# A Mamba and mixture-of-experts block on eight cores: chunks of 256 tokens instead of 512, one scan step per slot, and the scan's input product in PSUM

## Chip, cores and metric

One Trainium2 chip, all 8 NeuronCores. Each core computes one row of the batch (1024 tokens of 256 features), with the same program and no traffic between cores. The metric is the device time in microseconds of the slowest core, the median of several executions.

## What is computed

The reference, cut to what matters for one batch row (x is 1024 x 256):

```python
mod = silu(c) @ wmod                      # six rows of 256: sa, ca, ga, sb, cb, gb
h = layernorm(x) * (1 + ca) + sa
# Mamba part
x_ssm, x_gate = split(h @ W_in + b_in, 2)
xc = silu(causal_depthwise_conv4(x_ssm))
B, C = split(xc @ W_bc + b_bc, 2)         # 16 states
dt = softplus(xc @ W_dt + b_dt)
for t in range(1024):                     # state: 256 x 16
    state = state * exp(dt[t] * A) + (dt[t] * xc[t])[:, None] * B[t][None, :]
    y[t] = (state * C[t]).sum(-1) + xc[t] * D
out = (y * silu(x_gate)) @ W_out + b_out
x = x + ga * layernorm_affine(out + h)
# feed-forward part
h = layernorm(x) * (1 + cb) + sb
xn = layernorm_affine(h)
abel = gelu(xn @ aw1 + ab1) @ aw2 + ab2                    # 256 -> 1024 -> 256
w = softmax of the two largest of 6 router logits, else 0
moe = sum_e w[e] * (gelu(xn @ ew1[e] + eb1[e]) @ ew2[e] + eb2[e])   # 256 -> 512 -> 256
nonabel = moe @ expm(g0) @ expm(g1) @ expm(g2) @ expm(g3)
gate = sigmoid([abel, nonabel] @ gc_w + gc_b)
x = x + gb * (h + abel * (1 - gate) + nonabel * gate)
```

## The kernel before

The 1024 tokens are cut into NC = 2 chunks of CH = 512. Features lie on the 128 partitions in KD = 2 halves k, tokens along the free dimension. The 16 states of the scan are handled one after the other: a step is one state n of one chunk. In a step

- TensorE spreads row n of B and of C over all partitions, one matmul of 512 columns each, into the ring of three PSUM banks `bcp` (`spread`, L657);
- ScalarE has written exp(dt * A[n]) into one of RING = 6 places of `ring` (`decay`, L948);
- VectorE multiplies `dtx` by the B bank into `u`, which lies in SBUF (L1462, one instruction for each k), scans `ring` and `u` over the 512 tokens (L1476, one for each k, starting from `state` in the second chunk), keeps the last column in `state` (L1484, first chunk alone), and multiplies both halves by the C bank (L1488);
- GpSimd (POOL) adds the result to `y`, half 0 as soon as the product is there (L561) and half 1 only when the first scan of the next step is done (L565).

The core lines of a step on VectorE:

```python
V_.tensor_tensor(u[:, k, :], dtx[:, k, :], bcp[(2 * n) % 3][:], ALU.mult).then_inc(s_dbx, 1)
...
V_.tensor_tensor_scan(place[:, k, :], place[:, k, :], u[:, k, :],
                      0.0 if sc == 0 else state[:, n, k:k + 1], ALU.mult, ALU.add).then_inc(s_scan, 1)
...
V_.tensor_tensor(place, place, bcp[(2 * n + 1) % 3][:].unsqueeze(1).to_broadcast([P, KD, CH]),
                 ALU.mult).then_inc(s_hc, 1)
```

All engines walk through the same list of slots, `for slot in range(SLOT0, SLOT1)`; slots 0 to 31 hold one scan step each, and slots -16 to -1 come ahead of the first. `at(slot)` says what else runs in a slot. The front of a chunk (layer norm, input projection, convolution taps L1245, silu L1258, dt, B and C) runs in the 16 slots ahead of its scan; its back (gating, output projection, the normalisations of `back`, L1119 and L1291 to L1315) in the slots 0 to 3 behind it; its feed-forward part in 16 slots that begin 4 slots behind the scan's end. So the slots 36 to 51 hold the feed-forward part of the second chunk alone.

In the feed-forward part a slot of the kind `hidden` makes four 128x512 tiles of the hidden layer (six fp16 matmuls of 512 columns each, L758, since weights and inputs are split into a high and a low half), which ScalarE evicts twice by Gelu (L1028, L1029), and whose low half POOL (L497) or VectorE (L1352) forms. A slot of the kind `second` makes the outputs of 128 tokens in the banks `ep` (L777, L781), and VectorE adds each into `na` (L1369) or `ab`.

Besides, the four matrix exponentials (`exp_unit`, products L626 and transposes L621, 14 rounds of 4 matrices; VectorE takes rounds 1 to 4, ScalarE the others) fill the slots -14 to 17, and 16 weight pieces of 512 KB are loaded into `xr` and split (ScalarE L917 and L919, POOL L577) up to slot 15. `xr` is then loaded with x again. `mod_rows` (L603) broadcasts four of the modulation rows in slot -8. Small projections share one PSUM bank, `misc`, in an order written out by hand (`MISC`): each waits until the last one has been evicted.

Every place where an instruction of one engine waits for another is a semaphore wait in program order; nothing is scheduled at run time.

Of the kernel before, what the change touches and what calls it, by code (L numbers as in the profile page):

```python
# [13 lines left out]
def build_adaln_mamba_moe(nc, a, out):  # L14
# [3 lines left out]

# [6 lines left out]
    CH = 512  # L28
# [5 lines left out]
    MT = MA + NE * ME  # L34
    NOUT = NT + NE * NT
    D1 = D + 1
    RING = 6
# [5 lines left out]
    PIECES = 2 * MT // ME  # L43
    FFN0 = 4
    SLOT0, SLOT1 = -NS, NS * (NC + 1) + FFN0
    assert KD == 2 and NT == 4 and NS == 16 and ME == 4 and MA == 8 and NC == 2 and NROT == 4

    ctx = ExitStack()
    with ctx:
# [6 lines left out]
        def sem(name):  # L56
# [24 lines left out]
        d_skip = sb("d_skip", [P, KD])  # L81
# [16 lines left out]
        rows = sb("rows", [P, 5, D])  # L98


        ring = sb("ring", [P, RING, KD, CH])
        u = sb("u", [P, KD, CH])
        xin = sb("xin", [P, NT, D])
        xr = sb("xr", [P, NC, NT, D])
        res = sb("res", [P, NT, D])
        h1h = sb("h1h", [P, NC, KD, CH], f16)
        h1l = sb("h1l", [P, NC, KD, CH], f16)
# [4 lines left out]
        bcs = sb("bcs", [P, NC, CH], bf16)  # L112
        bcf = xin[:, 0:2, :].rearrange("p t d -> p (t d)")
        dt = sb("dt", [P, KD, CH])
        dtx = sb("dtx", [P, KD, CH])
        xnT = sb("xnT", [P, KD, CH])
        xnh = sb("xnh", [P, KD, CH], f16)
        xnl = sb("xnl", [P, KD, CH], f16)
        hid = sb("hid", [P, 2, ME, CH])
        hidh = hid[:, 0, :, :].bitcast(f16).rearrange("p m (l c) -> p (m l) c", l=2).rearrange("p (j m) c -> p j m c", j=2)  # L120
        hidl = hid[:, 1, :, :].bitcast(f16).rearrange("p m (l c) -> p (m l) c", l=2).rearrange("p (j m) c -> p j m c", j=2)
        full = sb("full", [P, FULL, CH])
        ab = sb("ab", [P, NT, D1])
        na = sb("na", [P, NT, D])
        y = sb("y", [P, KD, CH])
        state = sb("state", [P, NS, KD])
# [3 lines left out]
        rk, rk2 = [th[:, k, 0:NT * NE * NE].rearrange("p (t i j) -> p t i j", t=NT, i=NE) for k in range(KD)]  # L130
        rsum = sb("rsum", [P, NT, NE])
        wE = sb("wE", [P, NT, NE])

        dts = [dt, xs[:, :, 0:CH]]
        wT = dt[0:NE, 0, 0:CH]
        eb2r = dt[0:NE, 1, 0:D]
        zs = sb("zs", [P, NT, 1])
        gt = sb("gt", [P, NT, 1])

        ring_flat = ring[:, :, :, :].rearrange("p r k c -> p (r k c)")  # L140
        nr = [ring_flat[:, i * NT * D1:(i + 1) * NT * D1].rearrange("p (t d) -> p t d", t=NT) for i in range(NC)]
        naT = [ring_flat[:, 4 * KD * CH + i * D:4 * KD * CH + (i + 1) * D].rearrange("p (k c) -> p k c", k=KD)
               for i in range(2)]

        bcp = [pb(f"bcp{i}") for i in range(3)]
# [290 lines left out]
        def _(g):  # L436
# [70 lines left out]
            for slot in range(SLOT0, SLOT1):  # L507
                n, f, sc, b, m, q = at(slot)
                if slot == -7:
                    mod_rows()  # L510
# [1047 lines left out]
```

## Time and profile before

| | us |
|---|---|
| time, median of 3 runs | 497.34 (496.78 to 499.66) |
| the profiled execution | 496.99 |
| its span on the slowest core (core 0) | 494.9 |
| spans of the other cores | 485.7 to 493.3 |
| busy: TensorE / VectorE / ScalarE / GpSimd | 358.7 / 370.0 / 244.6 / 233.9 |
| DMA, mean over the span | 35 GB/s, 17.46 MB |

The profiled execution took 2.1 us more than its span, and it is 0.35 us below the median. Busy time is a mean over stages that have different limits, so the table by itself names no bound: the stages have to be looked at one by one.

### The profile page before, as it was taken

To read this page: it belongs to the slowest core of one execution; us is meant where nothing else is said; L and a number is where in the kernel's file an instruction comes from. 1 tells how busy PE (TensorE), PEld (TensorE's weight loads), DVE (VectorE), ACT (ScalarE), POOL (GpSimd) and SP (SyncE) were. 2 spreads that over 40 slices of the span, in tenths; PEclk is the share of its full clock that TensorE was granted. 3 is DMA by queue.
4 is the path that set the end of the run, shared out by engine and by line. 5 is a ranking of instruction groups with operands and counts; after the bars stand their busy time and mean duration, and the time that the engine had idled before them with its cause. 6 is when DMAs were issued, how large, how long until landed. Compare 5 with 4: busy or idle time off the path is not lost.

```text
span 494.9 us, 5646 instructions; the slowest of 8 cores (485.7 to 494.9 us)
## 1 busy us (share of the span) xinstructions
PE 358.7 (72%) x1879; PEld 236.6 (48%) x1896; DVE 370.0 (75%) x537; ACT 244.6 (49%) x395; POOL 233.9 (47%) x205
## 2 busy tenths in 40 slices
PE   0939474536756667587467989888767889999995
PEld 0725353423545426465233737354545557576573
DVE  2355999999999999999997899999593352223235
ACT  1452950542884469523636667653222482625432
POOL 2002624375666566667278368497254141303113
PEclk9998877767987879599797999999896999999998
DMA  6892121121212110020000000000000000000001
GB/s 174 241 157 7 44 85 42 42 85 40 88 43 71 58 44 0 1 85 0 1 0 0 3 0 1 1 1 1 1 1 0 1 18 27 0 2 1 0 1 42
DMA packets 22904, 17.46 MB, mean 35 GB/s; under 512 B 9686, under 2 KB 20060, under 8 KB 22876
## 3 DMA queue, kind: packets, MB, share of 16 engines
q1 hardware_dynamic: 20700, 15.01, 11.3%
q10 hardware_dynamic: 2176, 2.10, 1.6%
q8 instruction: 15, 0.25, 0.2%
q14 instruction: 13, 0.11, 0.1%
HBM read 16.05 MB, written 1.05 MB: 35 GB/s over the span
## 4 chain that ended last, share of the span: by engine, by line
PE 24%; DVE 18%; issue 8%; POOL 4%; ACT 4%; DVEq 0%; ACTq 0%; POOLq 0%
PE hp L758 8%; PE ep L777 8%; DVE ring L1476 5%; PE ep L781 4%; POOL hid L497 2%; ACT hid L1029 2%; DVE st_b L1119 2%; DVE u L1462 1%; PE misc L681 1%; POOL y L565 1%; DVE ring L1488 1%; DVE na L1369 1%; DVE y L1340 1%; PE bcp L802 1%; DVE res L1308 1%
## 5 line engine op out<-in xcount | busy, mean ns | idle before, releaser
L497 POOL TENSOR_TENSOR hid<-full,hid 128x512 f16<-128x512 f32 x40 | 51.2, 1295 | 72.4 <-ACT hid L1029 72.4
L1028 ACT ACTIVATE full<-hp,b 128x512 f32<-128x512 f32 x64 | 44.0, 688 | 81.2 <-PE hp L758 64.8
L565 POOL TENSOR_TENSOR y<-y,ring 128x512 f32<-128x512 f32 x29 | 37.3, 1287 | 83.4 <-DVE ring L1476 83.4
L777 PE MATMUL ep<-weh,hid 128*128 128x256 f16 x192 | 46.9, 282 | 9.6 <-DVE na L1369 9.4
L561 POOL TENSOR_TENSOR y<-y,ring 128x512 f32<-128x512 f32 x29 | 48.7, 1678 | 10.1 <-DVE ring L1488 9.6
L1476 DVE TENSOR_TENSOR_SCAN ring<-ring,state,u 128x512 f32<-128x512 f32 x32 | 49.8, 1561 | 0.0
L657 PE MATMUL bcp<-bcs,sel 128*128 128x512 bf16 x47 | 20.2, 447 | 40.1 <-DVE u L1462 21.8
L1352 DVE TENSOR_TENSOR hid<-full,hid 128x512 f16<-128x512 f32 x24 | 18.7, 778 | 39.7 <-ACT hid L1029 39.7
L758 PE MATMUL hp<-xnh,w1h 128*128 128x512 f16 x128 | 39.7, 392 | 11.3 <-ACT hid L1029 10.6
L777 PE MATMUL ep<-wel,hid 128*128 128x256 f16 x192 | 46.7, 281 | 0.0
L1476 DVE TENSOR_TENSOR_SCAN ring<-ring,u 128x512 f32<-128x512 f32 x32 | 46.0, 1477 | 0.0
L1369 DVE SCALAR_TENSOR_TENSOR na<-ep,wE,na 128x256 f32<-128x256 f32 x48 | 22.5, 478 | 30.9 <-PE ep L781 30.9
L1029 ACT ACTIVATE hid<-hp,b 128x512 f16<-128x512 f32 x64 | 43.5, 680 | 0.0
L626 PE MATMUL hp<-hid 128*128 128x256 f32 x128 | 39.0, 468 | 4.6 <-DVE hid L1191 3.5
L1462 DVE TENSOR_TENSOR u<-dtx,bcp 128x512 f32<-128x512 f32 x64 | 40.9, 679 | 0.2
L758 PE MATMUL hp<-xnl,w1h 128*128 128x512 f16 x128 | 39.0, 387 | 1.1 <-DVE xnl L1348 1.1
L1488 DVE TENSOR_TENSOR ring<-ring,bcp 128x1024 f32<-128x1024 f32 x32 | 39.0, 1219 | 0.8
L758 PE MATMUL hp<-xnh,w1l 128*128 128x512 f16 x128 | 39.5, 391 | 0.0
L626 PEld LDWEIGHTS hp<-hid 128*128 128x128 f32 x128 | 30.7, 243 | 11.5 <-issue 4.7
L657 PEld LDWEIGHTS bcp<-bcs,sel 128*128 128x128 bf16 x64 | 6.5, 103 | 50.1 <-DVE u L1462 20.4
L781 PE MATMUL ep<-weh,hid 128*128 128x256 f16 x192 | 30.1, 282 | 0.0
L777 PEld LDWEIGHTS ep<-weh,hid 128*128 128x128 f16 x192 | 19.4, 101 | 15.9 <-DVE na L1369 11.9
(256 smaller groups left out, 810.6 us busy)
## 6 DMA issues: line engine op xcount, KB each, us to landing
xr<-in_L_ffn_ew_dram SPq DMA_DIRECT2D x12, 512.0 KB, 3.5
xr<-in_L_ffn_aw_dram SPq DMA_DIRECT2D x4, 512.0 KB, 7.1
xin<-in_L_attn_x_dram SPq DMA_DIRECT2D x2, 512.0 KB, 4.4
ring<-in_L_wmod_dram SPq DMA_DIRECT2D x1, 1024.0 KB, 12.2
xr<-in_L_attn_x_dram SPq DMA_DIRECT2D x2, 512.0 KB, 3.8
out_dram<-ring SPq DMA_DIRECT2D x8, 128.0 KB, 1.7
hid<-in_L_ffn_gens_dram ACTq DMA_DIRECT2D x2, 256.0 KB, 4.7
hid<-in_gens_t_dram ACTq DMA_DIRECT2D x2, 256.0 KB, 7.3
```

Of the source, the lines that this page charges most:

```text
L497: G.tensor_tensor(hidl[:, h // ME % 2, h % ME, :], full[:, h % FULL, :], hidh[:, h // ME % 2, h % ME, :], ALU.subtract).then_inc(s_hlo_p, 1)
L561: G.tensor_tensor(y[:, 0, :], y[:, 0, :], ring[:, PLACE[sc][n], 0, :], ALU.add)
L565: G.tensor_tensor(y[:, 1, :], y[:, 1, :], ring[:, PLACE[sc][n], 1, :], ALU.add).then_inc(s_y, 1)
L626: last = M(ex_bank[i][:, mm * D:(mm + 1) * D], xm(i, lhsT)[:, k, mm * P:(mm + 1) * P], xm(i, rhs)[:, k, :], start=(k == 0), stop=(k == KD ...
L758: last = M(hp[h % 2][:], wpart[:, k, ms], xpart[:, k, :], start=(i == 0), stop=(i == 5))
L777: M(bank, hs(hidh, kk), wpart[:, w0 + kk, :], start=(kk == 0 and wpart is hi_w), stop=False)
L781: last = M(bank, hs(hidl, kk), hi_w[:, w0 + kk, :], start=False, stop=(kk == nk - 1))
L1028: A(full[:, h % FULL, :], hp[h % 2][:], ACT.Gelu, bias=b1[:, h:h + 1], scale=1.0 / WS)
L1029: A(hidh[:, j % 2, mm, :], hp[h % 2][:], ACT.Gelu, bias=b1[:, h:h + 1], scale=1.0 / WS)\
L1462: V_.tensor_tensor(u[:, k, :], dtx[:, k, :], bcp[(2 * n) % 3][:], ALU.mult).then_inc(s_dbx, 1)
L1476: V_.tensor_tensor_scan(place[:, k, :], place[:, k, :], u[:, k, :], 0.0 if sc == 0 else state[:, n, k:k + 1], ALU.mult, ALU.add).then_inc( ...
L1488: V_.tensor_tensor(place, place, bcp[(2 * n + 1) % 3][:].unsqueeze(1).to_broadcast([P, KD, CH]), ALU.mult).then_inc(s_hc, 1)
```

## The change

The kernel is written anew in most of its parts; the arithmetic stays the same.

- Chunks of CH = 256 tokens, four of them; a slot still holds one scan step, now of 256 tokens, so slots 0 to 63 scan. SLOT1 is 88. Every operation of front, back and step covers 256 tokens instead of 512, and many that were issued once for each half k are one instruction over both halves.
- The product `dtx` * B of both halves is one instruction, and its result lies in a PSUM bank of its own, `u_bank`, not in SBUF. The rows of B and C of a step share one bank (2 x 256 columns), two such banks alternate.
- The ring has 12 places of 256 tokens, used in turn; decays are made 4 steps ahead in the first chunk and up to about 8 later.
- POOL adds a step's result to `y` in one instruction for both halves, right behind the product with C, without the wait for the next scan.
- The feed-forward part of a chunk takes 16 slots as before, but of 256 tokens each: 4 slots hidden, 4 second, 4 hidden, 4 second. Two hidden tiles of 256 columns share a bank and are evicted by four Gelus of 256 columns. POOL makes three quarters of the low halves (half of them in the last chunk).
- Turning, rotation and mixing of every chunk come 16 slots behind its feed-forward part, through the bank `misc`.
- The exponentials have 8 units ahead of slot 0 and then 3 in each of the slots 0 to 15; the weight pieces have a staging buffer `stg` of their own and are spread up to slot 31; x is loaded once, into `xr`.
- The loads of `wmod` and of the rows ln_g and ln_b are issued ahead of W_dt and W_bc; ScalarE's queue loads c first and the eight matrices only behind the first modulation columns. `mod_rows` is moved to slot -12.

The diff, cut to the lines that the prediction speaks of:

```diff
-    CH = 512
+    CH = 256
...
-    RING = 6
+    RING = 12
...
-    SLOT0, SLOT1 = -NS, NS * (NC + 1) + FFN0
+    SLOT0, SLOT1 = -NS, NS * (NC + 1) + FFN0 + 4
...
-        u = sb("u", [P, KD, CH])
...
-        bcp = [pb(f"bcp{i}") for i in range(3)]
+        bc_bank = [pb(f"bc_bank{i}") for i in range(2)]
+        u_bank = pb("u_bank")
...
-        for slot, count in [(-14, 1), (-13, 1), (-12, 1), (-11, 1), (-6, 1), (-5, 1), (-4, 2)] \
-                + [(slot, 3) for slot in range(10)] + [(10, 1), (12, 1), (13, 4), (14, 4), (15, 4), (17, 4)]:
+        for slot, count in [(-11, 1), (-10, 1), (-9, 1), (-6, 1), (-5, 1), (-4, 2), (-3, 1)] \
+                + [(slot, 3) for slot in range(NS)]:
...
+        PIECE_SLOTS = [-7, -6, 3, 6, 9, 12, 15, 17, 19, 21, 23, 25, 26, 28, 29, 31]
...
-                    if i < NS * NC - 1:
-                        G.tensor_tensor(y[:, 0, :], y[:, 0, :], ring[:, PLACE[sc][n], 0, :], ALU.add)
-                        if n < NS - 1:
-
-                            g.wait_ge(s_scan, 2 * i + 4)
-                        G.tensor_tensor(y[:, 1, :], y[:, 1, :], ring[:, PLACE[sc][n], 1, :], ALU.add).then_inc(s_y, 1)
+                    G.tensor_tensor(y[:, sc % 2, :, :], y[:, sc % 2, :, :], place(i), ALU.add).then_inc(s_y, 1)
...
+                wait(pe, s_hc, g - 1)
+                for j in range(2):
+                    last = M(bc_bank[g % 2][:, j * CH:(j + 1) * CH], sel[:, j * NS + n:j * NS + n + 1].to_broadcast([P, P]),
+                             bcs[:, c % 2, :], start=True, stop=True)
...
+                for tile in range(2):
+                    h = ME * j + 2 * half + tile
+                    src = hp[half][:, tile * CH:(tile + 1) * CH]
+                    A(full[:, p % FULL, tile, :], src, ACT.Gelu, bias=b1[:, h:h + 1], scale=1.0 / WS)
+                    last = A(hidh[:, j % 4, 2 * half + tile, :], src, ACT.Gelu, bias=b1[:, h:h + 1], scale=1.0 / WS)
...
+            def step(g, between):
+                c, n = divmod(g, NS)
+                p, bank = place(g), bc_bank[g % 2]
+                v.wait_ge(s_bb, g + 1)
+                if n == 0:
+                    v.wait_ge(s_dtx, c + 1)
+                wait(v, s_scan, 2 * g)
+                V_.tensor_tensor(two(u_bank), dtx[:, c % 2, :, :], bank[:, 0:CH].unsqueeze(1).to_broadcast([P, KD, CH]),
+                                 ALU.mult).then_inc(s_dbx, 1)
+                for k in range(KD):
+                    v.wait_ge(s_dA, 2 * g + k + 1)
+                    v.wait_ge(s_dbx, g + 1)
+                    V_.tensor_tensor_scan(p[:, k, :], p[:, k, :], u_bank[:, k * CH:(k + 1) * CH],
+                                          0.0 if c == 0 else state[:, n, k:k + 1], ALU.mult, ALU.add).then_inc(s_scan, 1)
+                    if k == 0:
+                        between()
+                v.wait_ge(s_scan, 2 * g + 2)
+                if c + 1 < NC:
+                    V_.tensor_copy(state[:, n, :], p[:, :, CH - 1]).then_inc(s_tail, 1)
+                    v.wait_ge(s_tail, g + 1)
+                V_.tensor_tensor(p, p, bank[:, CH:2 * CH].unsqueeze(1).to_broadcast([P, KD, CH]), ALU.mult).then_inc(s_hc, 1)
```

## Rows read from the trace of the kernel before

**Rows 1.** Stages: start:end, length, busy PE, PEld, DVE, ACT, POOL, clock, DMA, GB/s

```profile
0.00:64.20 64.20, 35.65 (x122) 23.93 (x123) 33.79 (x61) 30.70 (x47) 14.35 (x34) 0.90 0.57 131
64.20:205.10 140.90, 83.22 (x312) 58.35 (x318) 138.98 (x151) 78.54 (x113) 78.08 (x49) 0.79 0.15 48
205.10:341.40 136.30, 108.36 (x620) 68.61 (x630) 128.77 (x174) 69.86 (x117) 90.56 (x70) 0.94 0.03 9
341.40:386.20 44.80, 32.63 (x181) 20.61 (x178) 29.89 (x62) 12.63 (x20) 21.61 (x23) 0.85 0.00 1
386.20:485.70 99.50, 95.80 (x637) 63.33 (x638) 32.23 (x75) 50.09 (x91) 24.38 (x24) 1.00 0.02 6
```

**Rows 2.** Groups by form, the scan step's instructions: busy us, mean ns, idle before

```profile
L1476 DVE TENSOR_TENSOR_SCAN ring<-ring,state,u 128x512 f32<-128x512 f32 x32 | 49.8, 1561 | 0.0
L1476 DVE TENSOR_TENSOR_SCAN ring<-ring,u 128x512 f32<-128x512 f32 x32 | 46.0, 1477 | 0.0
L1462 DVE TENSOR_TENSOR u<-dtx,bcp 128x512 f32<-128x512 f32 x64 | 40.9, 679 | 0.2
L1488 DVE TENSOR_TENSOR ring<-ring,bcp 128x1024 f32<-128x1024 f32 x32 | 39.0, 1219 | 0.8
```

**Rows 3.** Single lines: duration in ns, smallest/median/largest

```profile
L1476 DVE TENSOR_TENSOR_SCAN ring<-ring,u x32: 1193/1218/3081, 65.4 to 201.4; 128x512 f32<-128x512 f32 x32
L1462 DVE TENSOR_TENSOR u<-dtx,bcp x64: 654/680/689, 64.2 to 335.4; 128x512 f32<-128x512 f32 x64
L1352 DVE TENSOR_TENSOR hid<-full,hid x24: 658/693/1577, 250.6 to 473.4; 128x512 f16<-128x512 f32 x24
L1245 DVE SCALAR_TENSOR_TENSOR xc<-xs,conv_w,xc x12: 751/752/2679, 26.2 to 141.8; 128x512 f32<-128x512 f32 x12
```

**Rows 4.** Timeline of VectorE, one step that nothing disturbs

```profile
113.06 1.27 DVE L1462 TENSOR_TENSOR u<-dtx,bcp 128x512 f32<-128x512 f32 x2
114.25 2.33 DVE L1476 TENSOR_TENSOR_SCAN ring<-ring,u 128x512 f32<-128x512 f32 x2
116.61 0.17 DVE L1484 COPY state<-ring 128x2 f32<-128x2 f32 x1
116.82 1.22 DVE L1488 TENSOR_TENSOR ring<-ring,bcp 128x1024 f32<-128x1024 f32 x1
117.96 0.68 DVE L1198 SCALAR_TENSOR_TENSOR hid<-hp,hid 128x512 f32<-128x512 f32 x1
```

**Rows 5.** Groups by form, other work that shares the scan's stage

```profile
L1245 DVE SCALAR_TENSOR_TENSOR xc<-xs,conv_w,xc 128x512 f32<-128x512 f32 x12 | 14.5, 1217 | 2.8 <-ACT xc L955 2.5
L1369 DVE SCALAR_TENSOR_TENSOR na<-ep,wE,na 128x256 f32<-128x256 f32 x48 | 22.5, 478 | 30.9 <-PE ep L781 30.9
L561 POOL TENSOR_TENSOR y<-y,ring 128x512 f32<-128x512 f32 x29 | 48.7, 1678 | 10.1 <-DVE ring L1488 9.6
L497 POOL TENSOR_TENSOR hid<-full,hid 128x512 f16<-128x512 f32 x40 | 51.2, 1295 | 72.4 <-ACT hid L1029 72.4
```

**Rows 6.** Timeline, TensorE ahead of the first scan

```profile
37.31 5.84 PE L603 MATMUL bcp<-ring 128*128 128x512 f32 x8 [7.09 <-DMA sg<-in_L_attn_ln_b_dram]
```

**Rows 7.** Timeline, three units of the exponentials on TensorE

```profile
188.91 1.89 PE L626 MATMUL ep<-ab 128*128 128x256 f32 x8
190.64 1.89 PE L626 MATMUL ep<-na 128*128 128x256 f32 x8
193.67 0.60 PE L621 MATMUL ep<-ident,ab 128*128 128x128 f32 x4
```

**Rows 8.** Chain that ended last, behind the last scan: start, us, what

```profile
341.48 4.41 DVE y L1340 x2
386.24 1.90 PE hp L758 x8
449.09 2.76 PE hp L758 x12
```

**Rows 9.** Groups by form, the Gelu eviction on ScalarE

```profile
L1028 ACT ACTIVATE full<-hp,b 128x512 f32<-128x512 f32 x64 | 44.0, 688 | 81.2 <-PE hp L758 64.8 <-POOL hid L497 9.2 <-DVE hid L1352 4.9
```

More of the change, by code:

```diff
@@ L545, in _ @@
-                for h in lows_here:
-                    hidden_low(m, h)
-                if n == 13 and f == 1:
-                    for k in range(KD):
-                        g.wait_ge(s_sp, 2 * f + 2)
-                        G.tensor_tensor(dts[f][:, k, :], dts[f][:, k, :], th[:, k, :], ALU.add).then_inc(s_dt, 1)
-                if sc is not None and not (b == 0 and n < 2):
+                if slot == -NS:
+                    rstd(mv_f, rs_f, s_f_stat, 4, s_f_rstd, 0)
+                if n == 12 and ff is not None:
+                    rstd(mv_f, rs_f, s_f_stat, 4 * ff + 4, s_f_rstd, 2 * ff)
@@ L554, in _ @@
+                j = hidden_at(m, q)
+                if j is not None and not low_by_v(m, 2 * j):
+                    hidden_low(m, 2 * j)
+                if sc is not None:
                     i = NS * sc + n
@@ new lines, in _ @@
+                for pj in pieces_at(slot):
+                    if low_piece_by_v(pj):
+                        continue
+                    g.wait_ge(s_hi, pj + 1)
+                    hi_w, lo_w = piece_target(pj)
+                    G.tensor_tensor(lo_w, stage(pj), hi_w, ALU.subtract).then_inc(s_lo, 1)
+                if (n == 11 and f is not None):
+                    y_start(f)
+                if n == 4 and b is not None:
+                    g.wait_ge(s_b_hat, NT * b + 2)
+                    G.tensor_tensor(res[:], res[:], row(4), ALU.mult).then_inc(s_base, 1)
+                    g.wait_ge(s_base, 2 * b + 1)
+                    G.tensor_tensor(xr[:, b, :, :], xr[:, b, :, :], res[:], ALU.add).then_inc(s_base, 1)
@@ new lines, in second, with feed_forward @@
+                if part != 0:
+                    wait_lows(pe, m, 2 * j0 + nk // 2)
+                    for kk in range(nk):
+                        last = M(bank, hs(hidl, kk), hi_w[:, w0 + kk, :], start=False, stop=(kk == nk - 1))
+                    last.then_inc(s_eo, 1)
+            def feed_forward(m, q, half):
+                j = hidden_at(m, q)
+                if j is not None:
+                    hidden(m, j, half)
+                for o, at_half in outputs_at(m, q):
+                    if at_half is None:
+                        second(m, o, half)
+                    elif at_half == half:
+                        second(m, o, None)
```

1249 lines of the change are left out of this document (548 added, 701 removed).

## Prediction

> **What bounds the kernel now.** The page's busy shares hide the answer, so I first cut the span into stages [rows 1]. Ahead of the first scan step (0 to 64.2 us) nothing is full: DMA and a chain of single operations. From 64.2 to 341.4 the 32 scan steps run, and VectorE is busy 139.0 of 140.9 and 128.8 of 136.3 us: it is the bound, with only 9.4 us idle in 277.2. From 341.4 to 386.2 the chain of the second chunk's back runs, TensorE busy 32.6 of 44.8. From 386.2 to 485.7 TensorE alone works on the second chunk's feed-forward part (95.8 of 99.5, clock 1.00) while VectorE has 32 us to do; 9.2 us of gating and output end the span. The two big engines so take turns: 277 us of VectorE, 144 us of TensorE.
>
> Next, what VectorE does with its 277 us. The step that nothing disturbs takes 4.90 us from its first product to the next instruction [rows 4]; 32 of them are 157. The scans have a smallest time of 1.19 us and a median of 1.22, but means of 1.48 and 1.56, and a largest of 3.08 [rows 2, 3]. The products L1462 and L1488, with one operand in PSUM, never vary (654 to 689 ns). So instructions with two SBUF operands are held up while GpSimd works, and those with one in PSUM are not. The scans lose about 17.6 us by it (32 x 0.26 + 32 x 0.29, the second against 1.27 for the form with a state). The taps L1245 have a mean of 1.22 us; half of them, those ahead of slot 0, take the smallest time of 0.75, so the other six lose 5.5 together [rows 3, 5]. Summed over all forms in this way, collisions cost 38 us of the stage, 17.6 in scans, 21 elsewhere. Free of them and of idle time the stage would be 277.2 - 9.4 - 38.6 = about 229.
>
> **The change, part by part.**
>
> *Ahead of slot 0.* Now TensorE's `mod_rows` waits for the ln_b row until 37.3 and takes 5.8 us, and the projections for dt stand behind it, so dt is late [rows 6]. With that load issued earlier it lands by about 22 us by the same latency, and the front has half the tokens: h by 20, taps done by 28, `mod_rows` by 28, dt by 40. Then VectorE has the two first weight pieces (3.7 and 4.6 us, as now) and 3 us of exponentials. ScalarE's eight load issues (0.5 us each) now stand ahead of its first eviction and cost 4 us of it. First product at 53.5 instead of 64.2; between 50 and 58.
>
> *The step on VectorE.* The intercept of a product is 2 x 679 - 1219 = 139 ns, by L1462 and L1488 [rows 2]. A scan over 256 tokens is then 0.139 + (1.22 - 0.139)/2 = 0.68, 0.74 with a state; bounds 0.61 (half) and 1.22 (all fixed), and I take the intercept of the products because 139 ns is fixed in each operation that I can check. A step is 0.68 + 2 x 0.68 + 0.17 + 0.68 with the small overlaps of [rows 4]: 2.80 us in the first chunk, 2.92 in the next two, 2.72 in the last (no copy). Sixteen each, 44.8 + 93.4 + 43.5 = 181.8 us against 157 now: halving the tokens costs 25 us.
>
> A scan that reads one operand from PSUM, and a product written to PSUM, are in no row. The nearest are the products with one PSUM operand: 679 ns, where L1352 with two SBUF operands takes 658 at its smallest and 693 in the median [rows 3]. So I take 0, with -0.02 to +0.07 us for each scan, -3 to +9 us in all. The Trainium skill, "VectorE: DVE Perf Modes", section "The TRN2 errata", has 58 fixed cycles for an SBUF source and 120 for one in PSUM: by that an estimate of 65 ns more for each of 128 scans, 8 us. The trace speaks against a difference.
>
> *What else VectorE does in slots 0 to 63.* A 256-wide operation costs 0.42 to 0.48 us (L1369 in [rows 5]), two halves together 0.68. A front is 8.3 us (six taps 3.1, silu, dtx, gate and the split of B and C 3.4, statistics and hat 1.8), a back 9.0. Feed-forward per chunk: 14 outputs at 0.41, router 2.5, input 0.7, four low halves 2.8, mixing 2.2. The exponentials are 17 us, all in slots 1 to 5. By chunk of scan:
> - slots 0 to 15: 44.8 + 8.3 + 17 = 70.1
> - 16 to 31: 46.7 + 8.3 + 0.7 + 9.0 + 8.5 = 73.2 (six of the 14 outputs, no mixing)
> - 32 to 47: 46.7 + 8.3 + 0.7 + 9.0 + 13.9 = 78.6
> - 48 to 63: 43.5 + 0.7 + 0.7 + 9.0 + 13.9 = 67.8
>
> Sum 289.7, against 229 now. Of the 61 us more, 25 are the steps, the rest is feed-forward and back work that used to lie behind the last scan.
>
> *Collisions.* Scans read only one SBUF operand and should be free of them: 17.6 us gone. But GpSimd's add now begins right behind the product with C, just where taps, silu, gate or back begin. Outside the scans I count 72 operations with two SBUF operands now, 0.3 us lost by each; afterwards about 116 and 48 state copies: 38 us, between 15 and 55. The gain from moving the product to PSUM is thus eaten by the greater number of others.
>
> *TensorE in the same slots.* In slots 20 to 63 it has 24 matmuls of 256 columns per slot. Twelve of 512 take 2.6 us [rows 8], so these take 2.6, with small ones 3.4, against 4.6 to 4.9 for VectorE: covered. In slots 0 to 15 it has 24 products at 1.73 and 24 transposes at up to 0.60 [rows 7], 56 us, and 12 others: 68 us at full clock against 70 + 16 of collisions on VectorE. The clock was 0.79 there [rows 1]; the lighter slots 6 to 15 may be TensorE's: 4 us, between 0 and 15.
>
> *New waits on VectorE.* In slot 3 of each back it waits for GpSimd's rstd, which is queued behind the add of slot 2 and a low half (1.2 us each, [rows 5]): 3 us; in slot 1 for the output projection: 1 us. Behind that wait stand the step, and so the scan. Four times 3.5 = 14 us, between 8 and 25.
>
> *Spread of B and C, ring of 12, later pieces.* Two matmuls of 256 columns replace two of 512, made a slot ahead; places come free 12 steps later; a piece needs 2.1 us of ScalarE in slots of 4.9, where eight Gelus take 3.0: covered, else up to 1 us for each of five slots. Outputs leave as 256 KB at once: 0.
>
> *Behind the last scan.* Now 153.5 us. The back chain, from L1340 (4.4 us) to the first hidden matmul at 386.24 [rows 8], is 44.8. For 256 tokens: add 1.4, gate 0.8, projection 2.5, residual 0.85, three rounds of statistics and rstd 7.3, normalisations 6.3, outputs taken in between 1.5, transposes and eviction 3, hops 1.9: 25.5. The feed-forward part of 256 tokens: the eight second slots 21.0; a hidden pair needs 1.3 us of TensorE but four Gelus of ScalarE. One of 512 takes 0.69 and follows at 0.59 [rows 9]; of 256 then 0.37, so 1.46 for a pair: ScalarE is the bound there, 24.2 for both halves, and 5.5 for misc work. 50.7 together. Turn, rotation, mixing for two tiles in series behind it: 13. Sum 89.2, between 82 and 98: 64 us less than now.
>
> **The sum.** 53.5 + 289.7 + 38 + 14 + 4 + 89.2 = 488.4 us span; 2.1 around it, 490.5, against 497.0 for the profiled execution before: -6.5, -1.3%. The median of before lies 0.35 above that, so **490.5 us** is left as it is.
>
> It is a small difference of large terms: -10.7 ahead, -64 behind, +68 in the scan stage. The point of balance is at 5.50 us for each of the 64 slots; I forecast 5.40.
>
> **Rivals.**
> 1. *Few collisions.* GpSimd has gaps and the few microseconds of VectorE's other work seldom meet it; 20 instead of 38, waits 8: about 466. For it: idle times of GpSimd are long in [rows 5] (72 and 10 us ahead of two groups). Against: the add now starts just when that work does.
> 2. *The short slot shows every hand-over.* Slots shrink from 8.7 to 5.4 us, but the chains VectorE to GpSimd to VectorE, and ScalarE to TensorE to ScalarE, keep their lengths. With 0.4 us more in each of 64 slots: 516, slower. It decides from 0.10 us a slot on. For it: 9.4 us idle already at 8.7 us a slot. Against: operations are queued a slot ahead.
> 3. *TensorE is the bound of slots 0 to 15.* At the half clock its 68 us are over 100: +15, 505. For it: clock 0.79. Against: it is given more work at a time.
> 4. *The product in PSUM doesn't free the scans*, by 0.26 us for each of 128: +33, 524. Against: L1462 and L1488 never vary.
> 5. *PSUM costs each scan 65 ns.* +8: 498.
>
> **How the numbers follow.** Forecast 0.45 (its own range 480 to 500), rival 1 0.20, rival 2 0.15, rival 3 0.10, rival 4 0.04, rival 5 0.06. A measurement of this kernel tells about 1% from no change, 492.4 to 502.3. Faster: 0.27 of the forecast's 0.45, and rival 1, 0.47, rounded up for the low end of rival 5: 0.48. Same: 0.15 + 0.05 + part of 3: 0.24. Slower: 0.28. The range from 470 to 514 leaves out the edges of 1, 2 and 4.
>
> **What would show it.** First product near 53.5; the last product with C near 399; scans of 0.66 to 0.76 us without long ones; taps that still vary; VectorE busy over 93% from the one to the other; tail near 89, Gelus of 256 every 0.37. The prediction is wrong if a slot takes more than 5.5 us, by waits of VectorE for GpSimd or TensorE, or if the tail isn't below 98.

## The result and the profile after

| | before | after |
|---|---|---|
| time, median | 497.06 us (4 runs, 495.46 to 499.66) | 545.97 us (4 runs, 543.11 to 553.86) |
| ratio | 1 | 1.0969, 95% interval 1.0909 to 1.1028 |
| the profiled execution | 496.99 | 547.52 |
| its span on the slowest core (core 0 in both) | 494.9 | 546.0 |

The change makes the kernel slower by 9.7%. The forecast was 490.5 with a range from 470 to 514: wrong in sign and outside its range. In some executions of either kernel the cores of one die show a lower granted clock and take longer; the ratios leave these executions out, the medians don't.

First the stages, as in [rows 1], from the windows of the changed kernel, core 0 (start:end, length, busy PE, PEld, DVE, ACT, POOL, clock, DMA, GB/s). The four middle rows are the four chunks of scan steps.

```profile
0.00:57.90 57.90, 32.02 (x128) 25.03 (x129) 27.40 (x56) 23.21 (x47) 10.48 (x35) 0.96 0.65 151
57.90:150.50 92.60, 69.28 (x342) 57.14 (x341) 80.75 (x129) 50.70 (x100) 33.58 (x24) 0.89 0.07 23
150.50:262.60 112.10, 72.01 (x438) 53.98 (x436) 93.94 (x150) 76.72 (x157) 65.69 (x50) 0.85 0.12 38
262.60:365.10 102.50, 72.68 (x502) 55.64 (x502) 87.45 (x155) 63.70 (x144) 51.09 (x44) 0.82 0.01 3
365.10:456.30 91.20, 75.14 (x493) 56.25 (x494) 76.83 (x128) 46.22 (x111) 43.72 (x39) 0.76 0.01 4
456.30:546.00 89.70, 69.99 (x520) 55.20 (x517) 33.22 (x78) 35.33 (x87) 24.20 (x23) 0.88 0.02 7
...
57.90:456.30 398.40, 289.11 (x1773) 223.01 (x1772) 338.98 (x558) 237.34 (x510) 194.08 (x156) 0.83 0.06 18
```

The ends are near the plan: the first product comes 6.3 us earlier on core 0, and the tail (all that lies behind the last product with C) is 89.7 instead of 153.5 us. Core 0 flatters the first of these: over the eight cores the first product lies between 54.3 and 65.5 us before (mean 59.7) and between 51.6 and 57.9 after (mean 55.4). The scan stage loses more than both give: 398.4 us, or 6.22 a slot of 256 tokens, against 277.2, or 8.66 a slot of 512. VectorE is busy 339.0 of it and idle 59.4; before it was idle for 9.4. TensorE is busy 289 of 398, GpSimd 194. The clock has a part in it, a small one: core 0 has 0.83 over the stage, and core 4, with 0.87, takes 396.2 us, 55.6 of them idle.

Next the step itself. Durations of single lines of VectorE in the changed kernel (ns, smallest/median/largest), to be held against [rows 3]:

```profile
L1294 DVE TENSOR_TENSOR_SCAN ring<-ring,state,u_bank x96: 712/735/749, 151.3 to 454.8; 128x256 f32<-128x256 f32 x96
L1294 DVE TENSOR_TENSOR_SCAN ring<-ring,u_bank x32: 660/675/689, 58.7 to 149.0; 128x256 f32<-128x256 f32 x32
L1289 DVE TENSOR_TENSOR u_bank<-dtx,bc_bank x64: 675/685/697, 57.9 to 453.4; 128x512 f32<-128x512 f32 x64
L1121 DVE SCALAR_TENSOR_TENSOR xc<-xs,conv_w,xc x24: 477/485/2374, 29.4 to 307.8; 128x256 f32<-128x256 f32 x24
L1300 DVE COPY state<-ring x48: 169/170/1637, 60.0 to 364.3; 128x2 f32<-128x2 f32 x48
```

The scans take 0.675 and 0.735 us (forecast 0.68 and 0.74), and none is long any more. Taps and state copies, which touch SBUF alone, still reach 2.4 and 1.6 us: the collisions with GpSimd, by which an instruction of VectorE takes longer than its smallest time, have left the scans and stay with the rest.

Last, what VectorE waits for in the 398 us (total, times, longest):

```profile
DVE ab L1205 <- PE ep L743: 11.0, 3, 4.1
DVE u_bank L1289 <- PE bc_bank L604: 8.2, 4, 5.6
DVE xb L1181 <- POOL rs_b L458: 7.6, 3, 3.4
DVE hid L1198 <- ACT hid L955: 6.9, 4, 3.1
DVE res L1150 <- PE misc L657: 4.6, 3, 2.8
DVE xn L1192 <- ACT xnT L913: 2.7, 2, 1.8
DVE na L1214 <- PE ep L743: 2.6, 4, 1.1
```

With 2.6 us in two smaller rows that is 46 us in 25 waits, nearly all for results that another engine makes out of VectorE's own. The other 13 us are hops of 0.03 to 0.11 us between VectorE's own dependent instructions, some 10 of them inside the scan steps.

One wait of the largest row shows how a wait is made. TensorE of the changed kernel (start us, us, what, idle before), and VectorE behind it:

```profile
329.88 0.58 PE L675 MATMUL misc<-ident,wE 128*6 128x128 f32 x2 [5.62 <-DVE wE L1264]
330.26 0.42 PE L739 MATMUL ep<-wah,hid 128*128 128x257 f16 x1
330.47 0.42 PE L739 MATMUL ep<-wal,hid 128*128 128x257 f16 x1
...
333.79 0.31 PE L627 MATMUL misc<-h1h,w_inl 128*128 128x256 f16 x1
333.92 0.31 PE L627 MATMUL misc<-h1h,w_inh 128*128 128x256 f16 x1
```

```profile
332.39 0.69 DVE L1302 TENSOR_TENSOR ring<-ring,bc_bank 128x512 f32<-128x512 f32 x1
336.51 0.43 DVE L1205 SCALAR_TENSOR_TENSOR ab<-ep,ab_bc 128x257 f32<-128x257 f32 x1 [3.43 <-PE ep L743]
```

TensorE stands 5.6 us at the transposes of the router weights, which VectorE finishes only at the end of its slot. Of the output's 24 matmuls the first 16 then start 0.21 us apart, at the lower of the two clocks; 12 of the input projection come in between, and these and the last eight start 0.13 us apart (clock 0.81 in that stretch). So the output is 3.4 us late for VectorE's next slot, and the step is queued behind that output. (In the run with the router's transposes later, below, the same matmuls follow at 0.11.) A window of the same trace has the clock: 0.50 right behind the standstill.

```profile
330.20:333.60 3.40, 3.40 (x18) 2.37 (x16) 2.71 (x5) 1.97 (x5) 0.44 (x1) 0.50 0.00 0
```

### The profile page after: what moved, and what is told of

Same layout as the page of the kernel before. It is cut to its first block, busy times and chain, and to the rows that moved or that the text cites. A ratio compares the mean times of both kernels' runs of the same rounds, so it can differ in the third digit from the quotient of the medians.

```text
span 546.0 us, 7215 instructions; the slowest of 8 cores (529.1 to 546.0 us)
## 1 busy us (share of the span) xinstructions
PE 391.1 (72%) x2416; PEld 303.3 (56%) x2416; DVE 399.6 (73%) x690; ACT 295.9 (54%) x642; POOL 228.8 (42%) x214
## 4 chain that ended last, share of the span: by engine, by line
DVE 34%; PE 32%; issue 15%; ACT 11%; POOL 4%; ACTq 2%; DMA 1%; DVEq 0%; POOLq 0%; SPq 0%
PE ep L739 5%; DVE ring L1294 5%; PE hp L719 4%; DVE u_bank L1289 4%; PE hp L577 3%; DVE xc L1121 3%; PE ep L743 2%; PE ep L577 2%; DVE ring L1302 2%; PE misc L653 2%; ACT hid L955 2%; DVE na L1214 2%; PE misc L627 2%; DVE state L1300 1%; POOL y L518 1%
## 5 line engine op out<-in xcount | busy, mean ns | idle before, releaser
L719 PE MATMUL hp<-xn,w1h 128*128 128x256 f16 x512 | 94.7, 299 | 2.9 <-ACT xnT L913 1.3
L954 ACT ACTIVATE full<-hp,b 128x256 f32<-128x256 f32 x128 | 61.1, 477 | 39.9 <-PE hp L719 38.9
L1294 DVE TENSOR_TENSOR_SCAN ring<-ring,state,u_bank 128x256 f32<-128x256 f32 x96 | 66.9, 733 | 5.0
L604 PE MATMUL bc_bank<-bcs,sel 128*128 128x256 bf16 x128 | 27.8, 305 | 52.6 <-DVE ring L1302 52.5
L719 PEld LDWEIGHTS hp<-xn,w1h 128*128 128x128 f16 x512 | 53.0, 107 | 18.2 <-ACT hid L955 4.7
L955 ACT ACTIVATE hid<-hp,b 128x256 f16<-128x256 f32 x128 | 61.4, 479 | 0.0
L719 PE MATMUL hp<-xn,w1l 128*128 128x256 f16 x256 | 54.4, 298 | 0.0
L863 ACT ACTIVATE ring<-dts,neg_a 128x256 f32<-128x256 f32 x128 | 54.3, 500 | 0.0
L1289 DVE TENSOR_TENSOR u_bank<-dtx,bc_bank 128x512 f32<-128x512 f32 x64 | 43.9, 686 | 8.3 <-PE bc_bank L604 8.2
L604 PEld LDWEIGHTS bc_bank<-bcs,sel 128*128 128x128 bf16 x128 | 10.7, 103 | 64.2 <-DVE ring L1302 57.0
L1302 DVE TENSOR_TENSOR ring<-ring,bc_bank 128x512 f32<-128x512 f32 x64 | 44.0, 687 | 2.2
L1198 DVE TENSOR_TENSOR hid<-full,hid 128x512 f16<-128x512 f32 x20 | 21.5, 1074 | 24.5 <-ACT hid L955 24.5
```

What stands on the lines that cost most here:

```text
L719: last = M(o, wpart[:, k, ms], xpart[:, k, :], start=(i == 0), stop=(i == 5))
L863: A(place(g)[:, k, :], dts[:, c % 2, k, :], ACT.Exp, scale=neg_a[:, k, n:n + 1]).then_inc(s_dA, 1)
L954: A(full[:, p % FULL, tile, :], src, ACT.Gelu, bias=b1[:, h:h + 1], scale=1.0 / WS)
L955: last = A(hidh[:, j % 4, 2 * half + tile, :], src, ACT.Gelu, bias=b1[:, h:h + 1], scale=1.0 / WS)
L1289: V_.tensor_tensor(two(u_bank), dtx[:, c % 2, :, :], bank[:, 0:CH].unsqueeze(1).to_broadcast([P, KD, CH]), ALU.mult).then_inc(s_dbx, 1)
L1294: V_.tensor_tensor_scan(p[:, k, :], p[:, k, :], u_bank[:, k * CH:(k + 1) * CH], 0.0 if c == 0 else state[:, n, k:k + 1], ALU.mult, ALU.add ...
```

## The experiments

Theory A: VectorE stands because hand-overs through other engines are queued ahead of its step in slots that have become short. Theory B: TensorE has too much to do. Theory C: it is the collisions with GpSimd. Theory D came later: what is taken away comes back as the next wait. All times are medians; the ratio is to the kernel before on the same chip, where the changed kernel has 1.0969. "Stage" is from the first product with B to the last with C, on the core named.

**The step first.**

```diff
-                feed_forward_before(slot)
-                if b is not None and n == 3:
-                    back(b, 3)
...
                 if sc is not None:
                     step(slot, between)
...
+                feed_forward_before(slot)
+                if b is not None and n == 3:
+                    back(b, 3)
```

(`input_low` moves into `between`.)

> The changed kernel, but VectorE makes the scan step of a slot first and what it has to take from other engines (outputs of the feed-forward part, low halves, the last normalisation of a back, the low half of the input) behind its first scan or behind the step. Theory A (VectorE stands still because hand-overs from TensorE, ScalarE and GpSimd are queued ahead of the step; 31 us of the 46 us of waits in the trace of the changed kernel stand there): each gets 2.9 us more time, 20 to 28 us go, about 522 us. Theory B (TensorE has too much to do in the short slots): the waits move to the product with B, 540 to 550. Theory C (collisions with GpSimd are what is missing): no change, 546.

Measured 544.3 us, 1.0965 (1.0922 to 1.1008): nothing in the time. The waits in front of the step shrink (`ab` from 11.0 to 2.4, `xb` from 7.6 to 0.2), but new ones stand in the same stage (core 0, clock 0.86):

```profile
DVE na L1214 <- PE ep L743: 9.1, 4, 2.4
DVE lg L1236 <- PE misc L669: 8.9, 3, 4.8
DVE u_bank L1289 <- PE bc_bank L604: 8.2, 4, 5.6
DVE res L1150 <- PE misc L657: 5.2, 3, 2.8
DVE xn L1192 <- ACT xnT L913: 5.1, 3, 2.4
```

VectorE is idle for 55.9 us of this stage, as on core 4 of the changed kernel (55.6). The stage itself is 386.9 us instead of 396.2, all of it in busy time (331.0 instead of 340.6): the new order meets GpSimd less. The tail gives 6 us of that back, 92.0 instead of 86.1. Theory A had 20 to 28 us of waits for this and misses. The wait for `bc_bank`, the sign of B, is as it was; on core 4, at clock 0.81, it is 16.3 us.

**A third of TensorE's feed-forward work.**

```diff
-                    for wpart, xpart in ((w1h, xnh), (w1l, xnh), (w1h, xnl)):
+                    for wpart, xpart in ((w1h, xnh),):
...
-                        for wpart in (hi_w, lo_w):
+                        for wpart in (hi_w,):
...
-                    for kk in range(nk):
+                    for kk in range(nk - 1, nk):
                         last = M(bank, hs(hidl, kk), ...)
```

> The changed kernel with a third of TensorE's feed-forward work: only the product of the two high parts is made (2 of 6 matmuls of a hidden tile, and a third of the second layer and one more); the others are left out, every other engine does the same. The tail loses about 15 us under each theory (eight slots of second products, 21 us, to a third; the hidden ones stay with ScalarE). Theory A: the scan stage loses 8 to 14 us more, since only that part of a hand-over shrinks: about 520. Theory B: the scan stage loses 30 to 40, about 495. Theory C: tail alone, 531.

Measured 538.2 us, 1.0840 (1.0793 to 1.0886). Core 0, scan stage and tail:

```profile
52.40:441.50 389.10, 223.62 (x1087) 156.29 (x1085) 340.41 (x558) 236.38 (x511) 194.94 (x156) 0.72 0.06 18
441.50:521.20 79.70, 47.41 (x230) 30.47 (x230) 34.60 (x79) 34.32 (x86) 23.78 (x23) 0.70 0.02 7
```

Some 680 matmuls fewer in the scan stage take 7 to 9 us from it (389.1, against 396.2 and 398.4 on cores 4 and 0 of the changed kernel), nearly all from VectorE's idle time, now 48.7; on the four cores at clock 0.68 it stays at 397. The tail gives 10. Theory B, with 30 to 40 us, falls: the amount of TensorE's work is not the main thing that VectorE waits for. The 8 to 14 us of theory A are near. The test is weaker than it was meant to be, since the clock fell from 0.83 to 0.72 with the work: TensorE has 39% fewer matmuls and is busy only 23% less. My 15 us for the tail were too many as well.

**u in SBUF again.**

```diff
-        u_bank = pb("u_bank")
+        u_bank = sb("u_bank", [P, 512])
```

> The changed kernel with the product of dtx and B in SBUF again, nothing else. If the place in PSUM frees the scans, as the forecast says, 128 scans of two SBUF operands lose up to 0.26 us each: 560 to 579, with long scans in the profile. If it does nothing (rival 4), 546, and the scans are 0.68 to 0.74 with few long ones in both.

Measured 568.0 us, 1.1436 (1.1388 to 1.1483), 22 us slower than the changed kernel. Core 3:

```profile
L1294 DVE TENSOR_TENSOR_SCAN ring<-ring,state,u_bank x96: 716/751/2541, 155.9 to 474.3; 128x256 f32<-128x256 f32 x96
L1294 DVE TENSOR_TENSOR_SCAN ring<-ring,u_bank x32: 658/692/2552, 56.4 to 152.4; 128x256 f32<-128x256 f32 x32
```

The smallest times and the medians are nearly the same, the long ones are back. This part of the change is a gain and works as forecast (0.26 us for each scan was assumed; the means rise by 0.21 and 0.22). With the scans' 27.5 us VectorE's busy time in the stage rises by 23.9, to 362.9, so only some 4 us of these collisions had gone over to other instructions. Rival 4 falls.

**A third bank for B and C** in that kernel:

```diff
-        bc_bank = [pb(f"bc_bank{i}") for i in range(2)]
+        bc_bank = [pb(f"bc_bank{i}") for i in range(3)]
...
-                    spread(slot + 1)
+                    spread(slot + 2)
```

> The kernel of the run with u in SBUF (568 us), with the PSUM bank that this leaves free as a third bank for the rows of B and C, and their matmuls made two slots ahead instead of one. If TensorE and VectorE are coupled too tightly (each slot is as long as the longer of the two), the waits of the product with B go (10.9 us in that run) and some of those for the outputs: 555 to 560. If what VectorE waits for is a chain of its own that passes through TensorE and ScalarE, nothing changes but their names: 565 to 570.

Measured 564.2 us (556.2 to 569.3), with no ratio. The lowest, the one at a clock (0.87 to 0.88) like that of the runs with two banks, is 10 to 12 us below them (566.6 to 568.1). In the profiled execution the scan stage of core 0 takes 412.8 us at clock 0.74, against 421.0 with two banks (core 3, 0.80). The waits for `bc_bank` fall from 10.9 to 2.5 us, those for `ab` from 10.3 to 7.5, and 4.3 us come back as a wait for ScalarE's tanh. So the coupling through the banks shows, as expected; that it is worth some 8 to 12 us rests on two executions.

**GpSimd nearly idle.**

```diff
-                    G.tensor_tensor(y[:, sc % 2, :, :], y[:, sc % 2, :, :], place(i), ALU.add).then_inc(s_y, 1)
+                    G.tensor_tensor(y[:, sc % 2, :, 0:8], y[:, sc % 2, :, 0:8], place(i)[:, :, 0:8], ALU.add).then_inc(s_y, 1)
```

(The same for `hidden_low` and for the low parts of the weights. The sum over the states and the correction by the low halves are left out. A first form of this run, in which TensorE still read the low halves, gave no time.)

> The changed kernel with GpSimd nearly idle: its adds to y, its low halves of the hidden layer and of the weights are cut to 8 columns each, all waits kept; TensorE reads the high part in place of these low parts, with as many matmuls as before. Left out is so the sum over the states and the correction by low halves. Theory C (collisions): VectorE is busy 290 instead of 339 us in the scan stage, and the time falls by as much, to 497. Theory A (waits for hand-overs, 47 us in that stage): the busy time falls as well, but a part comes back as waits for TensorE and ScalarE, 510 to 520. If the waits were for GpSimd itself in disguise, below 490.

Measured 504.8 us, 1.0125 (1.0074 to 1.0176). Core 0, scan stage:

```profile
53.20:415.70 362.50, 279.35 (x1772) 219.05 (x1771) 281.94 (x558) 236.48 (x510) 65.45 (x156) 0.85 0.06 20
```

The same 558 instructions of VectorE take 281.9 instead of 339.0 us: collisions cost 57, or a little more, since GpSimd still works for 65 us here. Only 36 reach the stage, since the idle time grows from 59.4 to 80.6 (to 70 to 76 on the cores at clock 0.90 to 0.93). The time lies between the 497 of theory C and the 510 of A: C holds for the busy time, and a part of it comes back as waits.

**The same in the kernel before.**

> The kernel before with GpSimd nearly idle (adds to y and low halves of 8 columns, low parts replaced by high ones in TensorE's reads; that part of the sums is left out). The forecast counted 38 us of collisions in its scan stage from the difference of means and smallest times, and said the change only moves them. If the count was right, VectorE is busy 230 instead of 267.7 us in the scan stage and the time falls to about 460 to 465. If before had as many as the changed kernel (57 us by its idle-GpSimd run), it is busy 211 and the time is 440 to 450, and the change added none. If the idle time rises for it, 470 to 480.

Measured 454.8 us, against 497.3 on that chip. Core 1, scan stage:

```profile
61.40:304.90 243.50, 206.18 (x946) 134.88 (x947) 219.81 (x324) 148.85 (x230) 47.04 (x118) 0.80 0.10 33
```

VectorE is busy 219.8 there against 267.7: before had 48 us of collisions, not the 38 that I counted from means and smallest times. So the change adds only 9. VectorE's idle time rises here too, from 9.4 to 23.7 us (to 13 to 16 on the two cores at clock 0.88 and 0.89). With the idle time the two stages can now be taken apart (own work is what is busy with GpSimd nearly idle):

| scan stage, us | before | after | change |
|---|---|---|---|
| VectorE's own work | 219.8 | 281.9 | +62 |
| collisions with GpSimd | 47.9 | 57.0 | +9 |
| VectorE idle | 9.4 | 59.4 | +50 |
| length | 277.1 | 398.4 | +121 |

**One part alone: the product in PSUM, in the kernel before.**

```diff
-                    for k in range(KD):
-                        wait(v, s_scan, base - 1 + k)
-                        V_.tensor_tensor(u[:, k, :], dtx[:, k, :], bcp[(2 * n) % 3][:], ALU.mult).then_inc(s_dbx, 1)
...
+                        wait(v, s_scan, base + k)
+                        V_.tensor_tensor(bcp[2][:], dtx[:, k, :], bcp[0][:], ALU.mult).then_inc(s_dbx, 1)
...
-                if 0 <= slot < AHEAD:
-                    spread(slot + 1, 0)
+                if 0 < slot < NS * NC:
+                    spread(slot, 1)
```

> One part of the change alone, in the kernel before: the product of dtx and B goes to a PSUM bank, taken from the three of B and C; each half is multiplied and scanned in turn, since there is one bank for it. Scans then take 1.19 to 1.27 us without long ones, 17.6 us less; the turn from product to scan and back shows three times a step, about 0.3 us, 10 us in all. By this 489 us, ratio 0.985. If GpSimd's adds then meet other instructions instead, 495 to 500; if TensorE's two banks make VectorE wait, above 500.

Measured 521.0 us, 1.0492 (1.0426 to 1.0559). Core 0, the two chunks of scan steps:

```profile
61.30:201.90 140.60, 86.13 (x316) 60.37 (x322) 131.35 (x151) 78.69 (x113) 71.96 (x48) 0.74 0.15 48
201.90:363.20 161.30, 118.02 (x621) 73.23 (x629) 123.59 (x174) 70.82 (x119) 82.82 (x70) 0.88 0.03 7
```

In the first chunk VectorE is busy 131.4 instead of 139.0 us and idle 9.3 instead of 1.9: the freed collisions go into the turns from product to scan. The second chunk, where outputs of the feed-forward part come between the halves, takes 161 instead of 136 us, with 38 us idle: 10.6 for `na`, 7.8 for `ab` and 10.1 for `hid`, together 28.5 where it was 5.9. A likely reason, which no run isolates: with one bank the second product stands behind VectorE's wait for TensorE, and TensorE's next rows behind that product. As the bank is taken from B and C, the run tests the bank's price along with the part of the change. It also shows that idle time of this size, 47.0 us in its stage, can arise with slots of the old length.

**One part alone: the earlier loads, in the kernel before.** The loads of `s_ld_mod2` go right behind `conv_b`.

> One part of the change alone, in the kernel before: the loads of the last four columns of wmod and of the rows ln_g and ln_b are issued right behind the first small parameters. TensorE's modulation rows come 5 to 10 us earlier, and dt with them: the first scan step at 55 to 59 instead of 64.2 us, time 488 to 492 (ratio 0.98 to 0.99). If W_dt and W_bc, which now land later, are next in line, no change, 496.

Measured 499.0 us, 1.0006 (0.9961 to 1.0051): no change. The first product comes at 56.1 to 61.7 us on the eight cores, in the mean 1.3 us earlier than in the kernel before (54.3 to 65.5), and not the 5 to 10 us that were expected.

**Mending the waits.** Four runs on the changed kernel, since A and D were both still standing. First, with the step first, the router's transposes later:

```diff
-(s0 + 9, EARLY, "wt", c, s_wt, c + 1)
+(s0 + 9, AMID, "wt", c, s_wt, c + 1)
```

> The run with the step first (544 us), and TensorE's transposes of the router weights moved behind the first output of their slot. In the changed kernel TensorE stands 5.6 us before them and then goes at half clock. Theory A (a chain VectorE to TensorE to ScalarE in each short slot): the waits for the first two outputs shrink by 1 to 2 us a chunk, 538 to 541. Theory D, new after the run with the step first (whatever wait is removed, VectorE meets the next one, since its slot and TensorE's hang on each other): 543 to 545.

Measured 535.9 us, 1.0788 (1.0760 to 1.0817), 8 us less than with the step first alone. The stage is 6 us shorter (381.0 on core 2, idle 50.7), the tail 4 (87.8). TensorE on core 6 at the same place:

```profile
334.15 0.27 PE L739 MATMUL ep<-wah,hid 128*128 128x257 f16 x1
334.25 0.27 PE L739 MATMUL ep<-wal,hid 128*128 128x257 f16 x1
338.21 0.59 PE L675 MATMUL misc<-ident,wE 128*6 128x128 f32 x2 [3.68 <-DVE wE L1264]
```

The matmuls of the output now run 0.11 us apart ahead of the standstill. That is for A: the time is below the 538 to 541 that it had.

Then ScalarE takes the products of the exponentials at the start of a slot (the loop over `units_taken_at` moves from `setup` to ahead of `smalls(slot, EARLY)`).

> The changed kernel, but in slots 0 to 15 ScalarE takes the products of the exponentials at the start of a slot, ahead of its decays, and not at the end. If VectorE's 8 to 14 us of waits for the rows of B and C in the first chunk come from TensorE standing at the next unit until ScalarE has taken the last one (3.1 us at 117 us in the trace), they fall to 2 to 5: 538 to 541. If TensorE has too much to do there (rival 3 of the forecast), they stay, 546.

Measured 536.6 us, 1.0779 (1.0672 to 1.0886). In the first chunk the waits for `bc_bank` are 1.5 instead of 8.2 us on core 2 (clock 0.90 there, the changed kernel's core 0 had 0.89) and 3.9 on core 0 (0.84), and the chunk takes 84.5 and 88.1 us instead of 92.6. So A: TensorE did not lack time there, it stood at

```profile
117.40 2.70 PE L577 MATMUL hp<-hid 128*128 128x256 f32 x8 [3.13 <-ACT hid L826]
```

(from the changed kernel) and VectorE behind it for 5.6 us. Rival 3 of the forecast had the right place and mostly the wrong reason. Its own reason has a share: on the four cores of the changed kernel with a clock of 0.75 to 0.80 in the first chunk the chunk takes 98 to 99 us, against 93 to 94 on the others.

Then the last square root of a back early:

```diff
+                if b is not None and n == 2:
+                    rstd(mv_b, rs_b, s_b_stat, 12 * b + 12, s_b_rstd, 6 * b + 4)
```

> The changed kernel with GpSimd's last reciprocal square root of a back in slot 2, ahead of its add to y, and not in slot 3. The wait of xb L1181 (7.5 us in three chunks, the one that the forecast priced with 12 of its 14 us) goes to 0 to 1.5, the time to 539 to 541 by theory A. By theory D the gain is given back at TensorE's transposes of the next slot: 544 to 546.

Measured 547.3 us, 1.0911 (1.0861 to 1.0960): by the interval no different from the changed kernel. The wait for `rs_b` (7.6 us) is gone, and that for `xn` has grown from 2.7 to 8.0, nearly all of it in one place of the second chunk (core 3):

```profile
DVE xn L1194 <- ACT xnT L915: 7.2, 1, 7.2
```

That is D for the greater part: the same chain, awaited at its next link. The idle time of the stage falls by some 3 us (56.7 on core 3, 59.4 before), and whether the time gains as much the interval leaves open.

All four together:

> All four reorderings together: step first, router transposes later, ScalarE's evictions first, the last square root early. Theory A: the gains add, 2 + 4 + 6 + 6 us, 526 to 530. Theory D: 536 to 544. Collisions with GpSimd (55 us of VectorE's time in the scan stage, by the run with GpSimd idle) are untouched in both, so it can't reach the kernel before.

Measured 525.1 us, 1.0531 (1.0476 to 1.0585), 21 us less than the changed kernel, a little below the 526 to 530 of A. That is the sum of the single gains (10, 9 and at most 3), if not in the shares that A gave them. Scan stage, core 2:

```profile
57.40:431.60 374.20, 277.41 (x1752) 217.24 (x1751) 327.89 (x557) 233.86 (x505) 191.73 (x155) 0.86 0.06 19
```

The stage is 24 us shorter, but only 13 of them are idle time (59.4 to 46.3); 11 are busy time, fewer collisions. So three quarters of the idle time stand after all four.

**Collisions and waits together.** The kernel with all four, with GpSimd idle, with the adds to `y` alone cut, and with the adds on VectorE:

> The run with all four reorderings (525 us), with GpSimd nearly idle as in the run before of that kind (adds to y and low halves of 8 columns; that part of the sums is left out). If collisions (55 us there) and hand-overs are two separate costs that add, both are gone here: VectorE busy 284, gaps 35 to 45 in the scan stage, 482 to 490, below the kernel before and near my forecast without collisions. If they hide each other (fewer collisions only make longer waits), 495 to 505 as with GpSimd idle alone.

> The run with all four reorderings, only the 64 adds to y cut to 8 columns; GpSimd's low halves of the hidden layer and of the weights are whole. The adds are 64 of its some 120 long instructions in the scan stage: if each long instruction costs the same, 20 to 25 us of the 45 to 55 go, about 502. If it is the adds alone, which begin just as VectorE turns to its small work, 485 to 490; if the low halves alone, 520 to 525.

> The run with all four reorderings, and VectorE makes the 64 adds to y itself; GpSimd keeps the low halves. It adds 64 instructions of 0.60 to 0.69 us, 38 to 44 us of VectorE's work. If GpSimd's adds cost VectorE as much in collisions as they spare it, the time stays at 520 to 530; if collisions come from the low halves, 560 to 570. By the count of instructions (half of the collisions): 540 to 548.

Measured 494.3 (with no ratio), 512.3 (1.0175, 0.9984 to 1.0365: unclear) and 560.3 us (1.1143, 1.1006 to 1.1279) on a chip on which the kernel before took 505.5, so the stages are the better measure:

```profile
54.40:395.30 340.90, 262.11 (x1742) 208.63 (x1741) 277.21 (x557) 232.22 (x503) 61.52 (x155) 0.89 0.07 21
```

```profile
62.10:421.70 359.60, 264.40 (x1738) 211.18 (x1737) 303.38 (x557) 232.48 (x501) 124.27 (x155) 0.88 0.06 20
```

```profile
55.80:465.80 410.00, 291.88 (x1765) 226.94 (x1764) 357.86 (x620) 236.15 (x510) 109.33 (x94) 0.82 0.06 17
```

The first row: reorderings and an idle GpSimd together bring the stage to 340.9 us, 33 below the reorderings alone and 22 below the idle GpSimd alone. They nearly add (24 and 36 alone, 57 together), and even so VectorE is idle for 64 us, where 35 to 45 were expected. The second: of the 51 us of collisions in this kernel (327.9 - 277.2) the 64 adds make 24.5, half, as their number says, and as their share of GpSimd's busy time says too (67 of 130 us), so that the run doesn't tell the two measures apart. The third missed the 540 to 548 that the count of instructions gave: VectorE's own adds cost it 54.5 us more than their absence (357.9 - 303.4), since they collide too (mean 0.82 us each). GpSimd's help costs VectorE 24.5 us and spares it 54.5, and without it the stage is 36 us longer.

No version that computes the whole beats the kernel before. The best of the changed one is the kernel with all four reorderings, 5.3% behind it.

## Why the prediction was wrong

By its own terms, against the profiled execution:

| term, us | forecast | measured |
|---|---|---|
| first product | 53.5 | 57.9 |
| VectorE's own work, slots 0 to 63 | 289.7 | 281.9 |
| collisions | 38 | 57.0 |
| idle time of VectorE there | 18 | 59.4 |
| tail | 89.2 | 89.7 |
| around the span | 2.1 | 1.5 |
| sum | 490.5 | 547.5 |

- **New waits on VectorE, the step that failed.** I priced the waits that I could name, two places in each back, with 14 us, and TensorE in the first chunk with 4. Measured are 59.4. Of my two places `xb` costs 7.6 and `res` 4.6, near the forecast. (It has a slip here: 3 us and 1 us are 4 a back, not 3.5, and three backs lie in the stage, not four. The two slips nearly cancel: 12, where 12.2 are measured.) Not seen were the router's chain to `ab` (11.0), `hid` (6.9) and `xn` (2.7), and 13 of hops; the wait for the rows of B and C was 8.2 instead of 4. The mistake is in the word "covered": TensorE's 3.4 us a slot against VectorE's 4.6 to 4.9 compares two sums of work. TensorE spreads the rows for the next slot first, and may do it only when VectorE's product with C of the slot before is done; what it makes behind them is wanted at the start of VectorE's next slot. A chain that goes out of VectorE and back has to fit into that, whatever the sums are. The run with a third of TensorE's work shows that the sums do not decide: it takes 7 to 9 us from the stage. That the chains no longer fit because the slot was nearly halved is argued, not shown: no run changes the length of the slot alone, the four reorderings take away 13 of the 59 us, the third bank some 8 of the stage (beside u in SBUF), and for the rest the rows name the places and no run the cause.
- **Rival 2 comes nearest and was under-priced.** "The short slot shows every hand-over" stood at 0.4 us a slot and 0.15; measured are (59.4 - 18) / 64 = 0.65 us. My reason against it, that operations are queued a slot ahead, did not hold: one slot ahead covers less when it is the slot that shrinks.
- **Collisions.** 57 instead of 38, for the most part a fault of the count. It had 38 for before as well, where the idle GpSimd shows 48; the forecast had no growth from before to after, and 9 are measured. That they leave the scans was right. That the gain is eaten by the greater number of other instructions in the stage was right in the sum, but few of the same collisions moved: with the product in SBUF again only 4 of 27.5 us were saved elsewhere. The smallest time of a form is not its free time in a sum over many forms, and small instructions of 0.2 us that wait 1 us each are easily left out.
- **VectorE's own work** was 8 us less than forecast. As a difference, 61 more than before, it holds: measured 62.
- **The first product** is 4.4 us later on core 0; the eight cores have it between 51.6 and 57.9 us, in the range of 50 to 58 given. The gain was reckoned from core 0's 64.2, late among the eight; the mean gains 4.3 us, not 10.7.
- **The tail** is right to half a us on core 0 (86.0 to 90.4 on the eight), though a third of TensorE's work took 10 us from it, not the 15 that my shares of TensorE and ScalarE gave.
- **PSUM.** No cost of a scan's operand in PSUM: the smallest time is 0.660 us, where the same scan from SBUF has 0.658. By the fixed cycles in the Trainium skill, "VectorE: DVE Perf Modes", section "The TRN2 errata", an estimate had 65 ns more; the measurement decides against it for this instruction, and rival 5 falls with rival 4. Rival 1 (few collisions) falls too.

The two largest terms came within 3%, and the smaller ones decided. The point of balance was 5.50 us a slot, my forecast 5.40: a margin of 0.10 us, 6 us in all, was less than what the waits alone were off by.

## What to carry over

When a pipeline's slot is cut, count not only what each engine has to do in it but the longest chain that goes out of an engine and comes back to it, with its queueing; here the busy time was forecast to 3%, and the idle time to a third of itself. Where several waits hang on one chain, moving one may show nothing, or show itself in another place. A small test tells quickly whether an engine lacks time: cut its work, and see whether the wait for it shrinks; but look at the clock, which here fell with the work.

## What the runs showed of the hardware

- A standstill of TensorE cost twice. After 5.6 us of waiting the granted clock was 0.50 for the next 3.4 us, and matmuls of 257 columns started 0.21 us apart, then 0.13 at 0.81, against 0.11 in the run in which they came ahead of the standstill.
- The smallness of an instruction doesn't shield it from a collision. State copies of 128x2, 0.17 us alone, took up to 1.64, and taps of 0.48 up to 2.37. Cutting 64 adds of GpSimd (1.3 us each) gave VectorE 24.5 us. The Trainium skill, "SBUF — State Buffer", section "SBUF: two separate sides", has the port that both engines share as an exclusive lock for a whole instruction; the trace agrees in so far as these two lose 1.5 and 1.9 us at most, where GpSimd's own large instructions take 1.2 to 2.6.
- The output of a product in PSUM costs VectorE next to nothing (686 ns, 678 into SBUF in the mean). From either place the scan that needs it starts 0.11 us after its end, where independent instructions overlap by 0.09 us.
